# An attention layer's transposed one-hots compared by tensor-tensor against a spread partition number

## The edit

In the attention layer alone, the comparison that makes `hotT` reads the partition number as a second tensor, one value for each partition repeated 1280 times by a zero stride, where before it was the scalar operand of a tensor-scalar instruction. Tile, shape, type, place in the order and semaphores stay. The similar line of the layer behind it stays a tensor-scalar.

```diff
 def one_hots_T(b):
     dve.wait_ge(s_rel[b % 2], 16 * (b // 2 + 1))
-    dve.tensor_scalar(hotT[:, b % 2, :], hotT[:, b % 2, :], k.part[0:S, 0:1], None, ALU.is_equal).then_inc(s_hotT, 1)
+    dve.tensor_tensor(hotT[:, b % 2, :], hotT[:, b % 2, :], wide(k.part[0:S, 0:1], [S, B * K]), ALU.is_equal).then_inc(s_hotT, 1)
```

## The program it belongs to

```python
h = feat @ W
el = (feat @ al)[:, 0]
er = (feat @ ar)[:, 0]
e = el[src] + er[dst]
e = jnp.where(e >= 0, e, NEG_SLOPE * e)
seg_max = jax.ops.segment_max(e, dst, num_segments=n)
w = jnp.exp(e - seg_max[dst])
seg_sum = jax.ops.segment_sum(w, dst, num_segments=n)
w = w / seg_sum[dst]
out = jax.ops.segment_sum(w[:, None] * h[src], dst, num_segments=n)
```

## Where the time went without the edit

| What | us |
|---|---|
| median of three runs | 5508.38 (5493.11 to 5509.08) |
| the profiled execution's own time | 5480.64 |
| its span in the trace | 5475.3 |
| VectorE busy, whole span | 3798.0 |
| GpSimd busy, whole span | 3134.6 |
| first and last start of the changed instruction (50 of them) | 2718.1 and 3416.4 |
| VectorE busy, 2700 to 3440 | 554.14 |
| GpSimd busy, 2700 to 3440 | 561.56 |
| VectorE's idle time ahead of line 1790, ended by the gathers, 2710 to 3440 | 131.8 |

### One profiled run, no edit

The page is one execution under the profiler, slowest core; times in us unless marked ns, Lnnn a source line. Parts: engine busy times, 40 slices in busy tenths (PEclk is TensorE's granted clock), DMA queues, the critical chain, the costliest instruction groups (busy, mean ns, idle before and its releaser), DMA issues. The chain is left out here.

```text
span 5475.3 us, 74520 instructions
## 1 busy us (share of the span) xinstructions
PE 4535.4 (83%) x19353; PEld 3726.0 (68%) x19353; DVE 3798.0 (69%) x10880; ACT 1374.5 (25%) x3257; POOL 3134.6 (57%) x2805
## 2 busy tenths in 40 slices
PE   7929999889998899999667777488888888888882
PEld 4518999888887677777567777366666666666662
DVE  8854445477777566666667778357777777777786
ACT  0001111111111233333223333232322223222221
POOL 0017777676665555555477777246655565656643
PEclk9965555555555555555555555565555555555555
DMA  4033444333333333333334443211111111111110
GB/s 99 0 111 77 86 88 85 78 80 80 78 78 72 73 77 81 78 78 80 78 86 93 98 97 89 49 37 38 39 32 37 38 35 39 33 33 40 36 24 12
DMA packets 776336, 348.18 MB, mean 64 GB/s; under 512 B 664079, under 2 KB 723179, under 8 KB 773639
## 3 DMA queue, kind: packets, MB, share of 16 engines
q1 hardware_dynamic: 441027, 197.74, 15.0%
q0 software_dynamic: 82112, 84.18, 8.4%
q10 hardware_dynamic: 253000, 64.01, 5.4%
HBM read 255.81 MB, written 89.86 MB: 63 GB/s over the span
## 5 line engine op out<-in xcount | busy, mean ns | idle before, releaser
L1098 POOL DMA_INDIRECT rows<-scaled,w_src x1000 | 954.8, 955 | 408.0 <-issue 301.2
L1418 POOL DMA_INDIRECT rows<-x,w_src x500 | 475.6, 951 | 447.8 <-DVEq L1518 303.0
L1659 POOL DMA_INDIRECT rows<-x,w_src x500 | 561.6, 1123 | 180.8 <-issue 151.2
L2076 PE MATMUL pY<-wyv,rowsT 67*128 67x387 f32 x1000 | 643.5, 793 | 0.0
L2015 POOL DMA_INDIRECT rows<-x,w_src x500 | 558.0, 1116 | 142.6 <-issue 141.0
L2022 POOL TENSOR_TENSOR cen<-cen,gamma 100x1280 f32<-100x1280 f32 x75 | 252.7, 3370 | 640.5 <-DVE cen L2329 640.4
L2099 PE MATMUL pO<-vw,hot 128*100 128x192 f32 x1000 | 417.9, 519 | 73.2 <-DVE vw L2291 66.5
L1244 PE MATMUL pA<-hot,rows 128*64 128x100 f32 x2000 | 380.5, 376 | 77.8 <-DVE hot L1293 63.6
L2263 DVE TENSOR_TENSOR prod<-pY,xd 128x390 f32<-128x390 f32 x250 | 140.2, 561 | 411.5 <-ACT value L2161 411.4
L2076 PEld LDWEIGHTS pY<-wyv,rowsT 67*128 67x128 f32 x1000 | 306.0, 312 | 146.0 <-issue 128.7
L2100 PE MATMUL pO<-ws,xT 65*100 65x192 f32 x1000 | 396.6, 497 | 0.0
(11 more groups left out here) (289 smaller groups left out, 9220.4 us busy)
## 6 DMA issues: line engine op xcount, KB each, us to landing
hotT<-rel_rows SPq DMA_DIRECT2D x100, 500.0 KB
stackT<-in_edge_T_dram SPq DMA_DIRECT2D x500, 56.0 KB
rows<-x,w_src POOLq DMA_INDIRECT x1500, 2.7
rows<-scaled,w_src POOLq DMA_INDIRECT x1000, 2.6
xin<-in_x_dram ACTq DMA_DIRECT2D x100, 125.0 KB
hidden<-y SPq DMA_DIRECT2D x100, 125.0 KB
scaled<-y SPq DMA_DIRECT2D x100, 125.0 KB
xin<-hidden ACTq DMA_DIRECT2D x100, 125.0 KB
```

Source lines behind the costliest of these rows:

```text
L1098: pool.indirect_dma_start(self.rows[:, h, u, 0:D], None, self.table, bass.IndirectOffsetOnAxis(ap=self.k.w_src[:, t:t + 1].bitcast(U32), a ...
L1418: pool.indirect_dma_start(rows[:, b % 2, u, :], None, x, bass.IndirectOffsetOnAxis(ap=k.w_src[:, t:t + 1].bitcast(U32), axis=0)).then_inc( ...
L1659: pool.indirect_dma_start(rows[:, b % RB, u, :], None, x, bass.IndirectOffsetOnAxis(ap=k.w_src[:, t:t + 1].bitcast(U32), axis=0)).then_inc ...
L2076: ins = pe.matmul(pY[p % 2][:, i, 0:Y3 + HD], rowsT[:, t // Q % 2, t % Q, :], wyv[:, :], start=True, stop=True)
```

## Measured

Run time went up by 0.56%.

The changed kernel takes 5537.1 us (median of 8 runs, 5514.24 to 5545.06), the kernel before 5507.99 us beside it (8 runs): 29.1 us more, a ratio of 1.0056 with a 95% interval of 1.0044 to 1.0069. It is slower by a small but resolved amount.

A forecast was written before the change was run, and what follows sets the result against it. The prediction took GpSimd's unresting gathers to bound the attention stage. A shorter hold, about 0.87 us against 1.4, would save 0.5 us a batch, 25 us in all, giving 5484 us, range 5466 to 5538.

The forecast's parts named there:

- GpSimd paces this stage: Attention stage, 2750 to 3400: GpSimd busy 512.3 us, 138.7 us on fixed 0.30 us between gathers, never resting.
- VectorE has room: Attention stage: VectorE waits 131.8 us for gathers, so its idle time takes up 31 us more over 50 batches.
- the tensor-tensor form takes about 1.50 us in place of 0.88: The changed `hotT` instruction, 1280 elements: about 1.50 us instead of 0.88, 0.6 us more a batch.
- a gather waiting for `hotT` would slip in at its end, before `hot`: Between the one-hots: hold of 1.50 less 0.63, about 0.87 us, saving 0.5 us a batch, 25 us in all.
- The size on the other side: If nothing slips in between the one-hots: 0.65 us more a batch, 5541 us; slower by over 0.3% given 0.21.
- the prediction's 2.07 and 1.4: Gather holds a batch through both one-hots: 2.7 us less 0.63 after; about 1.4 before, 2.0 less half of 1.25.
- the strongest way to the other side: Nothing slips in between the two one-hots, so gathers are held through both: 5541 us; slower by over 0.3% given 0.21.

## Looking back

### Why the prediction was wrong

The main cause: GpSimd, which issues the 500 gathers of the attention stage without a rest, is held by VectorE's two one-hot instructions: a gather that asks while `hotT` runs waits to the end of `hot`, right behind it. The change made `hotT` 0.6 us longer and left that hold as it was. GpSimd's busy time on these gathers went from 561.6 to 594.1 us, 32.5 us more, and the kernel from 5507.99 to 5537.1, 29.1 us more. The prediction was 5484 us, 24 us the other way.

- That GpSimd paces this stage, and that VectorE has room: right. GpSimd's idle time stayed at 180.8 us in the stage, and VectorE's waiting for gathered rows rose from 131.8 to 143.1 us though it had 29.8 us more to do. A run settled it: the kernel before with one more VectorE instruction of 0.58 us a batch, of a kind that holds no gather, took 5486.15 us against 5506.1. VectorE did 29.0 us more, the gathers took 19.8 us less, and the time followed the gathers.
- That the tensor-tensor form takes about 1.50 us in place of 0.88: right, 1.48 us.
- That a gather waiting for `hotT` would slip in at its end, before `hot`, because one was seen to slip in between `ra` and `prod` (two other tensor-tensor instructions of VectorE, which multiply gathered rows): this step failed. All 47 gathers that asked during a `hotT` with `hot` behind it were held at least to the end of `hot`. The inference went from one pair of two-tensor instructions to another, from a single row of the trace. In the changed kernel `ra` and `prod` still let a gather in, 10 of 10, and `hotT` and `hot` still don't. The runs show in its place that `hot` holds a gather before it has begun. With the partition number read from PSUM, in three forms, `hotT` held none of the ten gathers that asked during it where `hot` was not next, while all 141 that asked where `hot` was next waited at least to the end of `hot`; these kernels took 5525.06 to 5533.36 us, against 5500.85 to 5511.12 before on the same chips. With `hot` made elsewhere in the step, so that another instruction followed `hotT`, gathers were let in at `hotT`'s end; that kernel took 5530.45 us, for `hot` then held the gathers by itself.
- Why `hot` holds a gather over the instruction ahead of it, and `prod` doesn't, is open. It isn't the moment of asking: with `hot` moved, gathers that asked 0.36 us before `ra`'s end, well before `prod` began, were let in too. It isn't the order of `hot`'s inputs: exchanged, the kernel took 5538.97 us. One difference that no run varied is that `hotT` lies on 100 partitions and `hot` on 128, while `ra` and `prod` both lie on 128.
- The size on the other side: the prediction gave 2.7 us less 0.63 a batch, and 5541 us, if nothing slipped in. Measured were 1.93 us a batch in place of 1.29, 0.64 us more, and 5537.1 us; the prediction's 2.07 and 1.4 were both a little high, by an average over the moment of asking. The mechanism named as the strongest way to the other side is the one that came, at its size; slower by over 0.3% had been given a chance of 0.21. That `hot` alone is enough for such a hold was not foreseen.

The Trainium skill, "GPSIMD Engine Reference", section 8, says that GpSimd shares its SBUF interfaces with VectorE and contends with instructions in a two-port mode or with two SBUF inputs. The traces agree: all 40 gathers that asked during the tensor-scalar `hotT` before, and all 50 during the tensor-tensor one, were held. They agree too with the partition number in PSUM, where `hotT` has one SBUF input, still takes 1.48 us and held none of the ten that asked during it without `hot` next. The traces show besides that `hot`, which has two SBUF inputs, held gathers from before its own start: with it next, gathers that asked during this `hotT` took 2.8 to 3.1 us in most batches.

The Trainium skill, "VectorE: DVE Perf Modes", section "What auto-detection actually checks", lets a one-source instruction on float32 run at two elements a cycle and a two-source one not. The rows agree with it: 0.88 us for the tensor-scalar on 1280 elements, 1.48 for the tensor-tensor.

### What to carry to other kernels

Where GpSimd issues gathers without a rest, price a VectorE instruction by how long it holds a gather, not by its own time: look for gathers that end 0.82 us behind the end of a VectorE instruction, and see how far ahead of it they began. The instruction that ends the hold can have set it before its own start, as `hot` did over the whole rest of `hotT`. Before building on a slot between two instructions, read several pairs of the kind that the change makes, since pairs that look alike differed here: one let in 10 gathers of 10, the other none of 47. Averages over the moment of asking mislead, because a held gather sets the moment of the next one.

### What the runs showed of the hardware that was not expected

- An idle-looking addition can speed a kernel up: 0.58 us more of one-input work a batch ahead of `hotT` let gathers ask before `hotT` began, and made the kernel 20 us faster.
- The moments repeat: in the changed kernel 26 of the 50 gathers that asked during `hotT` did so 0.48 to 0.50 us after its start. So making `hot` elsewhere in the step won only 0.12 us a batch in all, where 0.6 was expected: the released gathers met `hot`, and others met `ra`, at fixed places again.
- A gather that is under way can be caught in its last 0.12 us or so by the tensor-scalar `hotT`: in the kernel before, the 10 that asked 0.24 us ahead of it ended 0.12 us behind it, while the 14 that asked about 0.5 us ahead went through. With 0.58 us more of VectorE's work ahead of `hotT`, 42 batches had such a catch, of 0.05 to 0.32 us. In the changed kernel 7 gathers asked 0.24 to 0.32 us ahead of the two-tensor `hotT`, and none was caught.
- With one input in PSUM `hotT` held no gather by itself (0 of 10), like `z`, which also reads a PSUM and an SBUF input (0 of 6 in the kernel before). With `hot` next, all 141 were held. Yet `hotT` with two SBUF inputs did not hold the 23 gathers of the changed kernel that asked during the reduction just ahead of it. These runs don't explain why one instruction holds ahead of its start and another doesn't.
